# A one-core decoder layer: instruction orders of the first and middle rows exchanged, and a bound on the additions of expert outputs

### What does this kernel compute?

```python
x = x + attn(_layernorm(x))          # 16 heads of 128, one shared key/value head, l2-normed q and k, layernorm at the end
x = x + scan(ctx_1024, _layernorm(x))  # conv of 4, 16 states per channel, 512 channels, gate silu(z)
x = x + ffn(_layernorm(x))

def ffn(x):                          # x: 2048 tokens
    probs = softmax(x @ gate_weight.T)
    topv, topi = top_k(probs, 8)
    active = topv / topv.sum() >= 0.05          # weaker ones are left out
    for e in range(32):
        g, u = split(x @ w_gu[e].T)             # 2 x 192
        acc = acc + (silu(g) * u) @ w_d[e].T * combine[:, e][:, None]
    return acc
```

### Which lines change?

In `first_row()` and `row(b, r)` the calls of SyncE, TensorE, ScalarE, VectorE and GpSimd stand in another order; the same calls are made, with the same waits inside them. `last_row(b)` and the experts' loops keep their order. The indirect DMA that adds expert outputs gets a bound of 2047, and rows beyond it are dropped. Cut to the places spoken of (the other reorderings are of the same kind, mostly by one or two places):

```diff
 # SyncE, row(b, r)
+                load_bc(b, 11)
                 next_first(r)
-                load_bc(b, 11)
-                next_ctx(r)
                 load_bc(b, 12)
                 load_wout(b, 4)
+                load_wout(b, 6)
                 load_bc(b, 13)
+                next_ctx(r)
                 load_wout(b, 5)
-                load_wout(b, 8)
-                load_wout(b, 6)
-                load_wout(b, 9)
...
 # ScalarE, first_row()
                 neg_rates()
+                first_seed(0)
                 scan_pad(0, 0)
+                scan_pad(0, 1)
+                scan_pad(0, 2)
                 split_wkv()
+                scan_pad(0, 3)
+                scan_u(0)
+                norm_hi(0, 0)
+                norm_hi(0, 1)
                 split_wq(SPLIT_ORDER[0])
-                split_wq(SPLIT_ORDER[1])
...
 # VectorE, first_row()
             def first_row():
-                split_wq(SPLIT_ORDER[0])
                 first_stats(0, 0)
                 first_stats(0, 1)
...
                 first_norm(0, 0)
                 first_norm(0, 1)
                 convolution(0, 0)
+                convolution(0, 1)
                 first_norm(0, 2)
-                split_wq(SPLIT_ORDER[1])
                 first_norm(0, 3)
-                split_wkv()
                 norm_lo(0, 0)
                 norm_lo(0, 1)
-                split_wq(SPLIT_ORDER[2])
-                convolution(0, 1)
+                split_wkv()
+                split_wq(SPLIT_ORDER[0])
...
 # GpSimd, the addition of expert outputs
                 pool.indirect_dma_start(out=out, out_offset=bass.IndirectOffsetOnAxis(ap=add_ids[:, r:r + 1].bitcast(U32), axis=0),
-                                        in_=y_ring[:, r, :], in_offset=None, compute_op=ALU.add).then_inc(S[f"added{r % 2}"], 16)
+                                        in_=y_ring[:, r, :], in_offset=None, bounds_check=NTOK - 1, oob_is_err=False, compute_op=ALU.add).then_inc(S[f"added{r % 2}"], 16)
```

More of the change, by code:

```diff
@@ L434, in row @@
                 load_bc(r, 0)
+                load_bc(r, 2)
+                load_wout(r, 3)
+                store_x2(b)
                 load_wout(r, 0)
-                load_bc(r, 2)
                 load_bc(r, 3)
                 load_bc(r, 4)
-                store_x2(b)
+                load_wout(r, 1)
                 load_bc(r, 5)
+                store_xf(b)
+                load_wout(r, 2)
                 next_x(r)
[L442 to L445, removed]
                 load_bc(r, 6)
@@ L753, in first_row @@
                 scan_in(0, 2)
+                scan_in(0, 3)
                 norm_tr(0, 0)
-                scan_in(0, 3)
                 norm_tr(0, 1)
+                scan_params(0)
                 norm_tr(0, 2)
-                scan_params(0)
                 norm_tr(0, 3)
                 step_size(0, 0)
+                step_size(0, 1)
                 keys_values(0, 0)
-                step_size(0, 1)
+                step_size(0, 2)
+                step_size(0, 3)
                 keys_values(0, 1)
-                step_size(0, 2)
                 keys_values(0, 2)
-                step_size(0, 3)
                 q_piece(0, 0, 0)
+                keys_values(0, 3)
                 q_piece(0, 0, 1)
-                keys_values(0, 3)
+                key_tr(0)
                 q_piece(0, 0, 2)
                 q_piece(0, 0, 3)
-                key_tr(0)
                 q_tr(0, 0, 0)
+                q_tr(0, 0, 1)
                 scores(0, 0, 0)
+                q_tr(0, 0, 2)
                 scores(0, 0, 1)
-                q_tr(0, 0, 1)
                 scores(0, 0, 2)
@@ L878, in row @@
                 scores(b, 11, 3)
+                values(b, 11, 0)
+                values(b, 11, 1)
+                q_tr(b, 3, 0)
                 head_tr(b, 10)
-                values(b, 11, 0)
-                q_tr(b, 3, 0)
-                values(b, 11, 1)
                 q_tr(b, 3, 1)
@@ L917, in row @@
                 out_proj(b, 3)
+                head_tr(b, 15)
                 norm_tr(r, 0)
                 out_proj(b, 4)
+                out_proj(b, 5)
                 norm_tr(r, 1)
                 norm_tr(r, 2)
-                out_proj(b, 5)
+                out_proj(b, 6)
                 norm_tr(r, 3)
-                head_tr(b, 15)
-                out_proj(b, 6)
-                q_piece(r, 0, 0)
+                out_proj(b, 7)
                 keys_values(r, 0)
@@ L930, in row @@
                 keys_values(r, 3)
+                q_piece(r, 0, 0)
                 q_piece(r, 0, 1)
-                out_proj(b, 7)
                 out_proj(b, 8)
+                out_proj(b, 9)
                 scan_in(r, 0)
@@ L963, in row @@
                 values(r, 0, 1)
+                q_tr(r, 0, 3)
                 scores(r, 1, 1)
@@ L1004, in row @@
                 values(r, 4, 1)
+                scores(r, 5, 1)
                 q_piece(r, 2, 0)
+                q_piece(r, 2, 1)
                 scores(r, 5, 2)
+                out_tr(b, 0)
                 scores(r, 5, 3)
-                out_tr(b, 0)
-                q_piece(r, 2, 1)
+                scores(r, 6, 0)
+                head_tr(r, 4)
+                values(r, 5, 0)
                 out_tr(b, 1)
-                scores(r, 6, 0)
-                values(r, 5, 0)
-                head_tr(r, 4)
                 values(r, 5, 1)
                 scores(r, 6, 1)
-                q_piece(r, 2, 2)
                 out_tr(b, 2)
@@ L1019, in row @@
                 scores(r, 6, 3)
+                head_tr(r, 5)
+                scores(r, 7, 0)
+                values(r, 6, 0)
                 out_tr(b, 3)
+                q_piece(r, 2, 2)
                 q_piece(r, 2, 3)
-                scores(r, 7, 0)
+                values(r, 6, 1)
                 scores(r, 7, 1)
-                values(r, 6, 0)
-                head_tr(r, 5)
-                values(r, 6, 1)
                 logits(b)
@@ L1035, in row @@
                 values(r, 7, 1)
+                head_tr(r, 6)
+                q_tr(r, 2, 2)
                 scores(r, 8, 1)
                 scores(r, 8, 2)
-                q_tr(r, 2, 2)
                 scores(r, 8, 3)
@@ L1451, in first_row @@
                 value_copy(0, 0)
+                step_exp(0)
+                step_log(0)
                 key_squares(0)
+                value_copy(0, 1)
                 squares(0, 0, 0)
                 squares(0, 0, 1)
-                step_exp(0)
                 q_seed(0, "q0")
-                step_log(0)
                 q_scaled(0, 0, 0)
-                value_copy(0, 1)
                 q_scaled(0, 0, 1)
+                split_wq(SPLIT_ORDER[3])
+                key_copies(0)
                 squares(0, 0, 2)
-                key_copies(0)
                 squares(0, 0, 3)
@@ L1467, in first_row @@
                 q_copy(0, 0, 0)
+                q_copy(0, 0, 1)
                 exps(0, 0, 0)
+                q_copy(0, 0, 2)
                 exps(0, 0, 1)
@@ L1521, in first_row @@
                 decays(0, 3)
-                divide(0, 4, 0)
-                head_copy(0, 3)
-                divide(0, 4, 1)
+                squares(0, 2, 0)
                 exps(0, 5, 2)
                 exps(0, 5, 3)
-                squares(0, 2, 0)
+                divide(0, 4, 0)
                 squares(0, 2, 1)
+                divide(0, 4, 1)
+                head_copy(0, 3)
+                fill_lists()
                 q_seed(0, "g2a")
+                divide(0, 5, 0)
+                q_scaled(0, 2, 0)
+                exps(0, 6, 0)
+                divide(0, 5, 1)
                 head_copy(0, 4)
-                q_scaled(0, 2, 0)
                 q_scaled(0, 2, 1)
-                exps(0, 6, 0)
-                fill_lists()
-                divide(0, 5, 0)
                 exps(0, 6, 1)
-                decays(0, 4)
-                divide(0, 5, 1)
                 exps(0, 6, 2)
@@ L1541, in first_row @@
                 exps(0, 6, 3)
+                decays(0, 4)
+                head_copy(0, 5)
                 squares(0, 2, 3)
-                head_copy(0, 5)
+                divide(0, 6, 0)
                 q_seed(0, "g2b")
-                divide(0, 6, 0)
                 exps(0, 7, 0)
@@ L1552, in first_row @@
                 q_scaled(0, 2, 3)
+                q_copy(0, 2, 0)
                 divide(0, 7, 0)
                 head_copy(0, 6)
-                q_copy(0, 2, 0)
                 exps(0, 8, 0)
                 exps(0, 8, 1)
+                divide(0, 7, 1)
+                exps(0, 8, 2)
+                exps(0, 8, 3)
                 q_copy(0, 2, 1)
-                exps(0, 8, 2)
-                divide(0, 7, 1)
-                exps(0, 8, 3)
                 q_copy(0, 2, 2)
+                head_copy(0, 7)
                 q_copy(0, 2, 3)
-                head_copy(0, 7)
                 decays(0, 5)
@@ L1601, in row @@
                 q_copy(b, 3, 0)
-                q_copy(b, 3, 1)
```

(194 more changed lines are left out.)

222 lines of the change are left out of this document (98 added, 124 removed).

### What does the profiler show before the change?

One profiled execution on the slowest core, in us unless ns is written; L12 is line 12 of the kernel. 1 busy time (PEld: TensorE's weight loads), 2 busy tenths in 40 slices (PEclk: granted clock), 3 DMA queues, 4 the chain that ended last, 5 costly groups with the idle time before them and its releaser, 6 DMA issues.

```text
span 1623.6 us, 26011 instructions
## 1 busy us (share of the span) xinstructions
PE 1393.9 (86%) x6762; PEld 993.7 (61%) x6763; DVE 1108.8 (68%) x1549; ACT 936.9 (58%) x2422; POOL 493.5 (30%) x367
## 2 busy tenths in 40 slices
PE   1658998899999979999997999999853679999996
PEld 0336776554788745488873557876323557777774
DVE  2325668784978888487897758786876346666663
ACT  2445877435877833688783468777311346666652
POOL 0000001000002463100255210042442766666664
PEclk8679999999999999999998999999985789999998
DMA  7240798753268874336787425676932479999985
GB/s 270 105 145 28 197 302 205 200 138 102 59 158 228 185 201 114 106 89 160 215 207 187 102 87 128 161 190 149 233 87 93 98 156 247 237 237 230 247 189 68
DMA packets 137436, 265.44 MB, mean 163 GB/s; under 512 B 45945, under 2 KB 47434, under 8 KB 128513
## 3 DMA queue, kind: packets, MB, share of 16 engines
q0 software_dynamic: 36480, 126.75, 35.1%
q1 hardware_dynamic: 75120, 86.70, 18.2%
q10 hardware_dynamic: 25744, 50.87, 9.9%
HBM read 170.57 MB, written 46.21 MB: 134 GB/s over the span
## 4 chain that ended last, share of the span: by engine, by line
PE 42%; DMA 27%; DVE 12%; issue 10%; ACT 5%; POOL 2%; SPq 2%; POOLq 1%; DVEq 0%; ACTq 0%
DMA out<-y_ring,add_ids 14%; PE bank L671 10%; PE bank L694 7%; PE bank L654 5%; DMA y<-state 3%; DMA wout<-in_wout 3%; DMA y<-dbu 3%; PE pair L615 2%; PE pair L617 2%; PE pair L616 2%; DMA c_bc<-bc_dram 2%; PE bank L532 2%; PE pair L532 2%; DVE dbu L2033 1%; DVE state L2117 1%
## 5 line engine op out<-in xcount | busy, mean ns | idle before, releaser
L694 PE MATMUL bank<-wout,o_t 128*128 128x512 f32 x512 | 248.1, 641 | 23.5 <-DMA wout<-in_wout 19.2
L671 PE MATMUL bank<-v_aug,probs 128*128 128x129 f32 x2048 | 248.4, 276 | 7.6 <-ACT probs L1346 5.9
L671 PEld LDWEIGHTS bank<-v_aug,probs 128*128 128x128 f32 x2048 | 239.8, 192 | 23.9 <-ACT probs L1346 18.4
L2779 POOL DMA_INDIRECT lists<-entry,slot x128 | 205.1, 1603 | 100.3 <-DVE slot L2275 61.2
L1346 ACT ACTIVATE probs<-bank 128x512 f32<-128x512 f32 x256 | 152.9, 608 | 86.0 <-PE bank L654 40.0
L694 PEld LDWEIGHTS bank<-wout,o_t 128*128 128x128 f32 x512 | 103.8, 207 | 155.5 <-issue 155.1
L1355 ACT ACTIVATE decay<-delta,neg_a 128x511 f32<-128x511 f32 x256 | 165.1, 729 | 30.7 <-DVE state L2112 16.0
L2794 POOL DMA_DIRECT2D y<-dbu x32 | 29.0, 907 | 414.4 <-DVE dbu L2117 276.2
L2890 POOL DMA_INDIRECT out<-y_ring,add_ids x68 | 125.1, 1840 | 92.2 <-DMA out<-y_ring,add_ids 71.1
L2112 DVE TENSOR_TENSOR_SCAN state<-decay,state 128x1024 f32<-128x1024 f32 x64 | 144.8, 2280 | 4.9 <-ACT decay L1355 4.2
L2112 DVE TENSOR_TENSOR_SCAN dbu<-decay,dbu 128x1024 f32<-128x1024 f32 x64 | 144.3, 2279 | 5.1 <-ACT decay L1355 3.6
(11 more groups left out here) (242 smaller groups left out, 2846.1 us busy)
## 6 DMA issues: line engine op xcount, KB each, us to landing
y<-dbu POOLq DMA_DIRECT2D x32, 1024.0 KB, 9.9
wq<-wq_dram POOLq DMA_DIRECT2D x30, 1024.0 KB, 9.8
y<-state POOLq DMA_DIRECT2D x28, 1024.0 KB, 10.4
w_raw<-in_w_exp ACTq DMA_DIRECT2D x32, 768.0 KB
wout<-in_wout SPq DMA_DIRECT2D x64, 256.0 KB, 5.4
b_bc<-bc_dram SPq DMA_DIRECT2D x64, 256.0 KB, 4.4
c_bc<-bc_dram SPq DMA_DIRECT2D x64, 256.0 KB, 5.3
w_raw<-in_w_exp ACTq DMA_DIRECT2D x32, 512.0 KB
```

The lines of the kernel that those rows point to most:

```text
L671: mm = pe.matmul(bank_o[half][:, (t % 2) * (DH + 1):(t % 2 + 1) * (DH + 1)], probs[:, k, t * P:(t + 1) * P], v_aug[:, k, :], start=(k == 0 ...
L694: mm = pe.matmul((bank_o + bank_s)[t][:], o_t[:, h, t * P:(t + 1) * P], wout[:, h % 4, :], start=(h == 0), stop=(h == H - 1))
L2779: pool.indirect_dma_start(out=lists, out_offset=bass.IndirectOffsetOnAxis(ap=slot[:, t, k:k + 1].bitcast(U32), axis=0), in_=entry[:, t, :] ...
```

### How fast was the old version?

| what | value |
|---|---|
| median of 3 runs | 1625.5 us (1621.89 to 1635.25) |
| profiled execution, its own time | 1625.38 us |
| its span in the profile | 1623.6 us |
| TensorE matmul busy | 1393.9 us, 86% |
| VectorE busy | 1108.8 us, 68% |
| ScalarE busy | 936.9 us, 58% |
| GpSimd busy | 493.5 us, 30% |
| chain that ended last: TensorE, DMA | 42%, 27% |
| of it the DMA out<-y_ring,add_ids | 14% |

### What did the forecast say?

The prediction took TensorE to bound the gain in the expert stage. It summed 1625.5 - 12 (additions' bound) + 1.5 (row orders) = 1615 us, with a range of 1598 to 1635.

### Faster or slower?

New time over old: 0.9597, so faster.

The changed kernel takes 1559.0 us (median of 4, 1556.17 to 1566.09) against 1623.7 us (median of 4, one execution more than in the table before; 1620.17 to 1635.25): 64.7 us less, a ratio of 0.9597 with a 95% interval of 0.9548 to 0.9647. The prediction was 1615 us with a range down to 1598.

What follows compares the result with a forecast made beforehand.

Steps and rivals of the forecast that it cites:

- the orders of the rows remove no work: Reordered row calls: no work removed; the start's effect put at +1.5 us, with 10 us to either side.
- what VectorE does first can move the start either way: Ahead of 120 us, where TensorE idles 66.2 us: statistics instead of a weight split can move the start either way.
- little can be won behind 120 us: Behind 120 us TensorE is busy 254.2 of 280 us, so little gain there.
- the shorter additions leave TensorE as the limit: Expert stage: TensorE bounds the gain; half of its 21.9 us idle and 1 us of the tail, 12 us less.
- the 0.7 us estimated: Expert additions: landing of an expert's last, partly empty block shrinks by 0.7 us; 34 pairs give 24 us.
- GpSimd's instructions for them: Expert additions: GpSimd's instructions stay as many and as long.
- at least 22% of the places are empty: Expert stage, queue q0: packet count puts gathered places at most 78% filled; the bound drops some 1,470 packets.
- Its strongest way to the other side: Four rows: TensorE waits some 5 us longer in each for a later-queued copy or weight load; additions return 6 us: 1640 us.

### Why was the prediction wrong?

The kernel became 64.7 us faster (ratio 0.9597, 0.9548 to 0.9647) where 10 us were forecast, and the main cause is the start of the first row. Before, VectorE's first call was the split of a query weight that was still being loaded: it waited 26.9 us, while the rows for the normalization statistics, the next call, were there at 6.5 us. The second half of the convolution, on which the scan's parameters hang, stood behind three more splits, of two query weights and the key/value weights. With only the calls ahead of the softplus reordered, the kernel before took 1592.8 us instead of 1624.5 (ratio 0.9821, 0.9780 to 0.9862), 29 us less. With the first split alone put ahead again, the changed kernel fell back to a ratio of 0.9727, some 21 us slower. That undo gave the wait back, 27.5 us long, and moved the first product of the scan's parameters from 33.3 to 48.2 us.

Point by point:

- The prediction said that the orders of the rows remove no work and that what VectorE does first can move the start either way, and it put both at +1.5 us with 10 us to either side. This is the step that failed. With the first row's orders alone the kernel gained 40 us by the ratio (0.9753), with the middle rows' alone 10 us (0.9937). The stretch of 0 to 120 us did show TensorE idle for 66.2 us at a granted clock of 0.75, and that idle time was left without asking what ended it. VectorE's waits in that stretch list 26.9 us for ScalarE's du (L1340), which waits for the weight load, and 30.0 us for du (L1309). The statistics started 23.6 us earlier once the split stood behind them (6.5 instead of 30.1 us), but that is not what the split alone cost: put ahead again alone, it delayed the scan's first product by 14.9 us of the 24.4. The calls behind the first two statistics had to wait for the last of the small inputs until 14.2 us even then. The convolution's place cost 5.1 us of the 24.4, and the rest was not separated.
- It said that little can be won behind 120 us. Nearly so. The middle rows' orders alone gave 10 us. In one crossing from row to row TensorE had waited 4.8 us for a normalization that stood on VectorE behind a scan input; that scan input had waited 5.3 us for a broadcast load. In the new order the wait is gone.
- It said that the shorter additions leave TensorE as the limit, and took half of TensorE's idle 21.9 us and 1 us more: 12 us less. With the bound alone the kernel took 1613.9 us against 1624.5, a ratio of 0.9925 (0.9890 to 0.9959): 11 to 12 us. The size was right, but the terms behind it were not, so this is luck. A pair of additions got shorter by 9.2 / 34 = 0.27 us, not by the 0.7 us estimated, and the chain of additions was 9.2 us shorter, near the 8.2 us of the whole expert stage: the additions set the gain. In the stretch of the additions TensorE was busy for 290 us in both kernels, and its idle time fell by 9 us, from 40 to 30 us, so it had room left. GpSimd's instructions for them did not stay as long either: 120.2 us together instead of 125.1.
- It read from the packet count that at least 22% of the places are empty. The share was near: 126.75 - 122.30 = 4.45 MB less, which at 2,048 bytes is 2,173 rows, 25% of the 8,704 places. The way there was wrong, since the places that an indirect DMA drops are counted as packets too; the agreement was luck.
- Its strongest way to the other side was that the rows' order makes TensorE wait 5 us longer per row: 1640 us. No kernel with new orders was slower than the kernel before. What the later query weight splits and stores cost by themselves no run measured.

The parts add up: 0.9753 x 0.9937 x 0.9925 = 0.9619 beside 0.9597 measured for all three.

VectorE did nothing for 26.9 us although the rows for the next call had landed, so a call's place in the list can cost this much. The Trainium skill says of the queues, in PSUM — Partial Sum Buffer, section Engine vs sequencer instructions: "ScalarE/VectorE/GpSimdE queues are strict FIFO." The trace agrees: VectorE's next call started at 30.1 us, behind the one that waited.

Still open is the rest of the first row. With all of the first row's orders exchanged the scores start at 73.3 us, with only the calls ahead of the softplus moved at 86.8, and the times of these two kernels differ by 11 us by the ratios, with intervals that overlap. The trace shows VectorE waiting 16.7 us at the softplus where only the start was moved, and the new order puts that call behind the norms of keys and queries; no run separated it.

### What carries over to other kernels?

Where an engine's list opens with a call whose input is a large load, compare the time that its first call started with the time that the inputs of the calls behind it landed. That difference is the most that the move can give: here it was 23.6 us, and the split's place was worth 14.9, because the calls behind had waits of their own. A reorder adds and removes no call, and can still be worth the largest idle stretch in the profile, so price it by the wait that ends that stretch, not by the size of the move.

A lead won at the start stayed to the end here: with only the first calls moved it was 28.3 us at the first output projection, 37.1 us at the end of the last and 31.6 us at the end of the span. Between the first and the last projection TensorE was busy for 695.4 of 729.7 us before. What such a lead becomes where the engines behind it are less busy, no run tested.

### What did the runs show of the hardware?

- A row that the bound drops from an accumulating indirect DMA is still a packet. The page counts 36,480 packets in queue q0 with and without the bound, and these lines of the page, the kernel before first and then the one with the bound alone, show some 2,180 packets moved to the class under 512 B:

```profile
DMA packets 137436, 265.44 MB, mean 163 GB/s; under 512 B 45945, under 2 KB 47434, under 8 KB 128513
```
```profile
DMA packets 137435, 260.99 MB, mean 162 GB/s; under 512 B 48125, under 2 KB 49614, under 8 KB 128512
```

- What such a dropped row still costs stays open. In the expert stage queue q0 took 36.0% of 423.6 us of 16 engines before, 152.5 us, and 34.8% of 415.4 us, 144.6 us, with the bound alone; but it took 133.8 us in the changed kernel, and 131.5 and 127.6 us in the changed kernel with its first split or its convolution put back. For 2,173 rows that is 0.06 to 0.18 us of one engine saved per row, where a packet of this queue took 0.148 us on average before. The Trainium skill states in DMA: Bandwidth & Descriptors, section Why small descriptors are slow, that each packet carries a fixed overhead of about 3 cycles. No run here shows it apart.
- The landing of an addition shows no fall with its rows dropped: the median was 6.4 us before and 6.8 us with only the first calls moved, both without the bound, and 6.3 us in the changed kernel and 7.0 us in it with the convolution put back, both with it. Only the shortest fell, from 4.7 us to 3.6 and 3.2.
- TensorE's clock was lower behind idle time at the start. Before, the x_dbl matmuls (L585) followed a wait of 8.8 us for ScalarE and took 1061 ns in the median, near the 1.2 GHz level; in the changed kernel there was no such wait and the median was 744 ns, a mix of both levels; with the convolution's second half put back TensorE waited 10.6 us there and the median was 1061 ns again. From 33 to 60 us the granted clock was 0.63 before, 0.87 after and 0.63 with that half put back.
- The clock is part of the gain. The same 6,762 matmuls kept TensorE busy for 1393.9 us before and 1377.1 us after, with a mean granted clock of 0.933 and 0.951, so of the 69.2 us by which the span shrank 16.8 us are matmuls that took less time, and 52.4 us are idle time of TensorE that went.
- The last row's output projection, whose code the change doesn't touch, varied between kernels by the landing of its weights: TensorE waited 5.5 to 12.7 us for them. A difference of up to 7 us in one profiled execution can be that alone.
